# First attention: the diagonal corners of a query block packed into one score tile

## The chip, the cores and the metric

The kernel runs on one core of a Trainium2 chip. The metric is the device time of one execution in microseconds. Before the change it is 1699.83 us, the median of 3 runs (1699.82 to 1701.13).

## The reference, cut to what matters

The program is two transformer layers in a row. The change touches the first attention alone: 2 sequences of 2048 rows, 16 heads of width 16, causal. For each head:

```python
scores = jnp.einsum('bhqd,bhkd->bhqk', q, k) / sqrt(d_k) + mask   # mask: -1e8 above the diagonal
attn = jax.nn.softmax(scores, axis=-1)
out = jnp.einsum('bhqk,bhkd->bhqd', attn, v)
```

The other stages (normalisations, projections, the mixture of experts, the second attention, the ternary feed-forward) are the same before and after.

## The kernel before

`phase_attention` computes the first attention in 8 units: 2 sequences times 4 groups of 4 heads. In a unit the 2048 queries are cut into 4 blocks of 512, taken in the order 2, 0, 3, 1 (`TURN`). For query block q the keys run in tiles of 128: 4q tiles that lie wholly below the diagonal, and 4 diagonal tiles. Diagonal tile d needs only the queries from 128d on, so it is 512, 384, 256 or 128 columns wide. Each tile is one step; a unit has 40 steps.

In a step TensorE first makes the scores of 4 heads (L966, keys as weights, 50 rows; two heads lie in the two halves of the partitions and run at the same time). Each pair of heads is a part of two PSUM banks; there are three such PSUM tiles, `ps_first`, `ps_second` and `ps_third` (`SCORE_BUFS`). ScalarE takes the exponential of one part per instruction (L868) and writes `probs`. For the two narrow diagonal tiles both parts go through one instruction. On the diagonal GpSimd then sets the 128x128 square above the diagonal to zero (L854). At last TensorE multiplies values by probabilities (L983): 17 columns of `V` (16 values and a one, which gives the denominator) are the weights, the probabilities move in full fp32, and the four heads use four column groups of 17 columns each and add into `ps_o`. A full fp32 matmul stands in the trace as two weight loads and two matmuls.

TensorE's queue is written out by hand: the scores run `LEAD` parts (4 or 5) ahead of the step that is weighed. After a block VectorE copies the sums out, TensorE spreads the denominators with two more matmuls into `ps_o` (L996, L997) 3 steps later (5 for block 0, `SPREAD_AFTER`), VectorE copies them (L935, `norm_ok`), divides and splits the result, and SyncE stores it (L787). `ps_o` has two slots; the first weighing of a block waits for `norm_ok` of the block before the last one. SyncE also brings the queries and keys of unit u+2 (`load`, L565 to L566) once unit u is scored, and moves expert weights in between (L803, L809).

Of the kernel before, what the change touches and what calls it, by code (L numbers as in the profile page):

```python
# [8 lines left out]
F32 = mybir.dt.float32  # L9
F32R = mybir.dt.float32r  # L10
BF16 = mybir.dt.bfloat16
# [5 lines left out]
P = 128  # L17
# [4 lines left out]
TB = 4  # L22
# [690 lines left out]
def phase_attention(k):  # L713
# [7 lines left out]
    TILE_LIST = [(s, t, max(0, (t - TB * TURN[s]) * P)) for s in range(SLICES) for t in range(TB * (TURN[s] + 1))]  # L721
    NT = len(TILE_LIST)
    LAST = [max(g for g, (at, _, _) in enumerate(TILE_LIST) if at == s) for s in range(SLICES)]
    DIAG = [g for g, (s, t, _) in enumerate(TILE_LIST) if t >= TB * TURN[s]]
    STEPS = [(u, g) for u in range(UNITS) for g in range(NT)]
    SCORE_BUFS, PROB_BUFS = 3, 4
    LEAD = {0: 4, P: 4, 2 * P: 5, 3 * P: 4}

    SCORES, END = [], []
    for at, (_, g) in enumerate(STEPS):  # L730
        SCORES += [(at, p) for p in (((0, 1),) if TILE_LIST[g][2] >= 2 * P else ((0,), (1,)))]
        END.append(len(SCORES))
    SPREAD_AFTER = [5 if q == 0 else 3 for q in TURN]
# [4 lines left out]
    with ExitStack() as mem:  # L738
# [6 lines left out]
        probs = sb("probs", [P, PROB_BUFS, HG, BT], F32)  # L745
# [3 lines left out]
        result = sb("attention_result", [P, BT], F32)  # L749
# [17 lines left out]

        ones_in, pick_ok, zero_ok, scores_ok, exp_ok, mask_ok, pv_ok, sums_ok, picked_ok, norm_ok, result_ok = sems(
# [5 lines left out]
        with nc.Block() as block:  # L774

            def score_block(s, parts, off):

                if len(parts) == 1:
                    return ps_s[s % SCORE_BUFS][:, :, off:BT]
                return ps_s[s % SCORE_BUFS][:, :, 0:2 * (BT - off)].rearrange("p h (m c) -> p m h c", m=2)  # L780
# [15 lines left out]
            def _(sp):  # L796
# [14 lines left out]

                wait_parts(sp, k, BLOCKS)
                load_ones(sp, io, K[1], ones_in)
                for c in chunks_of(0, LONG[0]):
                    load_chunk(c)
                load(sp, 1, 1)
                for u in range(UNITS):
                    g, b = group_and_batch(u)
                    for s, q in enumerate(TURN):
# [11 lines left out]
                        if u == UNITS - 1 and s == 1:  # L831
# [11 lines left out]
            def _(pool):  # L843
                pool.memset(pick_f32[:, :, :], 0.0).then_inc(pick_ok, 1)
# [3 lines left out]
                for at, (u, g) in enumerate(STEPS):  # L848
                    if g in DIAG:
                        off = TILE_LIST[g][2]  # L850
                        block_of = probs[:, at % PROB_BUFS, :, off:off + P]
                        pool.wait_ge(exp_ok, END[at])

                        pool.affine_select(out=block_of, in_=block_of, compare_op=ALU.is_ge, fill=0.0, base=0,  # L854
                                           pattern=[[0, HG], [1, P]], channel_multiplier=-1).then_inc(mask_ok, 1)

            @block.scalar
            def _(act):
                for s, (at, parts) in enumerate(SCORES):
                    u, g = STEPS[at]  # L860
                    off = TILE_LIST[g][2]
                    if at >= PROB_BUFS and parts[0] == 0:
                        act.wait_ge(pv_ok, at - PROB_BUFS + 1)
                    out = probs[:, at % PROB_BUFS, 2 * parts[0]:2 * parts[-1] + 2, off:BT]
                    if len(parts) == 2:
                        out = out.rearrange("p (m h) c -> p m h c", m=2)
                    act.wait_ge(scores_ok, s + 1)
                    act.activation(out, score_block(s, parts, off), ACT.Exp).then_inc(exp_ok, 1)  # L868
# [11 lines left out]
            def _(dve):  # L880
# [3 lines left out]
                dve.tensor_copy(pick[:, :, :], pick_f32[:, :, :]).then_inc(pick_ok, 1)  # L884
                def split_chunk(c):
# [9 lines left out]
                def last_result():  # L895
# [14 lines left out]
                    dve.tensor_tensor(result[:, :], sums[:, s % 2], ps_s[2][:, 0], ALU.mult).then_inc(norm_ok, 1)  # L910
                    dve.wait_ge(norm_ok, 4 * n + 4)
                    dve.wait_ge(stored[s % 2], 16 * ROWS_OUT * (n // 2))
                    dve.tensor_copy(out_hi[:, s % 2], result[:, :]).then_inc(norm_ok, 1)
                    dve.wait_ge(norm_ok, 4 * n + 5)
                    dve.tensor_tensor(out_lo[:, s % 2], result[:, :], out_hi[:, s % 2].bitcast(F32), ALU.subtract
                                      ).then_inc(result_ok, 1)

                for u in range(UNITS):
                    for s in range(SLICES):
# [19 lines left out]
                        dve.tensor_tensor(result[:, :], sums[:, s % 2], inv[:, :], ALU.mult).then_inc(norm_ok, 1)  # L939
# [3 lines left out]
                        dve.tensor_copy(out_hi[:, s % 2], result[:, :]).then_inc(norm_ok, 1)  # L943
                        dve.wait_ge(norm_ok, 4 * n + 4)
                        dve.tensor_tensor(out_lo[:, s % 2], result[:, :], out_hi[:, s % 2].bitcast(F32), ALU.subtract
# [3 lines left out]
            def _(pe):  # L949
                pe.wait_ge(zero_ok, 1)  # L950

                def scores(s):
                    at, parts = SCORES[s]
                    u, g = STEPS[at]
                    j = u % 2
                    turn, t, off = TILE_LIST[g]
                    q = TURN[turn]
                    if g == 0 and parts[0] == 0:
# [5 lines left out]
                    out = score_block(s, parts, off)  # L964
                    for p, h in itertools.product(parts, range(2)):
                        last = pe.matmul(out[:, p, h] if len(parts) == 2 else out[:, h],  # L966
# [1582 lines left out]
```

## Time and profile before

| what | value |
|---|---|
| median of 3 runs | 1699.83 us |
| span of the profiled execution | 1699.4 us, granted TensorE clock 0.969 in the mean |
| busy over the whole span | PE 93%, DVE 55%, ACT 55%, POOL 26% |
| first attention, first to last exponential | 102.7 to 611.0 us |
| exponentials in it (L868) | 576 instructions, 591 us of summed durations |

The times of the runs contain 0.4 us that the span does not. Busy times on TensorE count the pipeline's latency, so two instructions that follow each other overlap in them, and ScalarE's durations overlap in the same way. What an instruction or a group really takes of its engine is read from its start to the start of the next one while the engine has no pause.

### The profile page before, as it was taken

The numbers are of one execution on the slowest core, as the hardware profiler recorded it, in microseconds if no ns is written. First come the engines' busy times: TensorE is split into PE (matmuls) and PEld (weight loads), VectorE is DVE, ScalarE is ACT, GpSimd is POOL, SyncE is SP. The second block draws the span as 40 slices with busy tenths as digits, with TensorE's granted clock in tenths as the row PEclk, the third lists the DMA queues.
The fourth block names the chain that finished last, engine by engine and source line by source line (L and its number), as shares of the span: only waits on it lengthen the run. The fifth ranks groups of instructions, "written<-read, shape, count | busy, mean of one in ns | idle before, by whom it ended". The sixth has DMA issues, their size and how long they took to land. (4 is left out here: it accounts for less than half of the span.)

```text
span 1699.4 us, 30767 instructions
## 1 busy us (share of the span) xinstructions
PE 1587.1 (93%) x10259; PEld 1103.2 (65%) x10260; DVE 939.6 (55%) x1843; ACT 941.8 (55%) x1458; POOL 442.3 (26%) x496
## 2 busy tenths in 40 slices
PE   6989999999999979999799999999579988997998
PEld 5833333333333348888578888888468977996887
DVE  6726656666545557788433333333356655756785
ACT  5779999999999954444122222222243344343332
POOL 0101121121121114656222222222333013002665
PEclk9989999999999989999899999999789998998999
DMA  7892856856724158224711111111402020000001
GB/s 236 216 252 91 193 163 144 197 161 143 168 37 70 24 174 321 76 72 155 263 54 50 49 49 53 47 52 52 139 25 75 1 75 1 1 1 4 26 31 44
DMA packets 88103, 169.40 MB, mean 100 GB/s; under 512 B 13588, under 2 KB 47892, under 8 KB 84852
## 3 DMA queue, kind: packets, MB, share of 16 engines
q1 hardware_dynamic: 80716, 146.83, 30.6%
q0 software_dynamic: 7152, 21.01, 3.8%
q8 instruction: 67, 1.10, 0.3%
q14 instruction: 40, 0.33, 0.1%
q10 hardware_dynamic: 128, 0.13, 0.1%
HBM read 96.67 MB, written 71.26 MB: 99 GB/s over the span
## 5 line engine op out<-in xcount | busy, mean ns | idle before, releaser
L983 PE MATMUL ps_o<-probs,V 128*17 128x512 f32 (+3 forms) x2560 | 293.4, 536 | 1.4 <-POOL probs L854 1.2
L868 ACT ACTIVATE probs<-ps_third 128x1024 f32<-128x1024 f32 x192 | 200.5, 1044 | 1.1 <-PE ps_third L966 1.1
L868 ACT ACTIVATE probs<-ps_second 128x1024 f32<-128x1024 f32 (+1 forms) x192 | 199.9, 1041 | 1.3 <-PE ps_second L966 0.5
L854 POOL TENSOR_SCALAR_AFFINE_SELECT probs<-probs 128x512 f32<-128x512 f32 x128 | 91.4, 727 | 419.1 <-ACT probs L868 418.9
L868 ACT ACTIVATE probs<-ps_first 128x1024 f32<-128x1024 f32 (+1 forms) x192 | 189.7, 988 | 2.0 <-PE ps_first L966 1.5
L1750 DVE COPY slot_hT<-ps_hT 128x512 f32<-128x512 f32 x71 | 49.1, 692 | 195.5 <-PE ps_hT L1792 195.5
L1800 PE MATMUL ps_slot_y<-we_out,slot_hT 128*128 x568 | 134.9, 380 | 2.5 <-issue 1.7
L2320 POOL TENSOR_TENSOR h_lo<-h,h_hi 128x512 fp32r<-128x512 f32 x64 | 89.5, 1415 | 177.8 <-DVE h L2362 177.8
L2199 ACT ACTIVATE probs<-ps_s,neg_row_max 128x512 f32<-128x512 f32 (+2 forms) x80 | 49.3, 624 | 120.0 <-DVE neg_row_max L2147 120.0
L1711 POOL DMA_INDIRECT routed_rows<-slot_y,home_row x71 | 69.3, 976 | 171.5 <-ACT slot_y L1730 166.8
L1800 PEld LDWEIGHTS ps_slot_y<-we_out,slot_hT 128*128 128x128 f32 x568 | 102.5, 190 | 14.7 <-issue 3.7
L937 DVE RECIPROCAL inv_denominator<-inv_denominator 128x512 f32<-128x512 f32 x31 | 103.9, 3353 | 1.1
L983 PEld LDWEIGHTS ps_o<-probs,V 128*17 128x17 f32 x2560 | 45.0, 95 | 82.7 <-issue 58.5
L1725 ACT ACTIVATE slot_xT_hi<-ps_xT 128x256 fp32r<-128x256 f32 x71 | 27.2, 383 | 118.4 <-PE ps_xT L1779 118.4
L1730 ACT ACTIVATE slot_y<-ps_slot_y 128x256 f32<-128x256 f32 x71 | 27.2, 383 | 106.8 <-PE ps_slot_y L1800 106.8
L142 PE MATMUL ps_o<-v_hi,pT_hi 128*128 128x256 f32 x272 | 81.2, 298 | 2.2 <-DVE pT_lo L2152 2.0
L1735 ACT ACTIVATE slot_silu<-ps_slot_mid 128x512 f32<-128x512 f32 x71 | 42.5, 599 | 71.1 <-PE ps_slot_mid L144 71.1
L1761 DVE TENSOR_TENSOR slot_h<-slot_silu,ps_slot_gated 128x512 f32<-128x512 f32 x71 | 48.8, 688 | 57.2 <-PE ps_slot_gated L144 57.2
L143 PE MATMUL ps_o<-v_lo,pT_hi 128*128 128x256 f32 x272 | 77.6, 285 | 0.0
L144 PE MATMUL ps_o<-v_hi,pT_lo 128*128 128x256 f32 x272 | 77.6, 285 | 0.0
L2336 ACT ACTIVATE h_hi<-ps_h,b_columns 128x512 fp32r<-128x512 f32 x64 | 43.2, 687 | 60.3 <-PE ps_h L2412 60.1
L935 DVE COPY inv_denominator<-ps_o 128x512 f32<-128x512 f32 x31 | 21.5, 692 | 97.9 <-PE ps_o L997 97.9
(318 smaller groups left out, 4195.9 us busy)
## 6 DMA issues: line engine op xcount, KB each, us to landing
weight_parts<-weight_hi SPq DMA_DIRECT2D x20, 512.0 KB, 4.4
weight_parts<-weight_lo SPq DMA_DIRECT2D x20, 512.0 KB, 5.1
we_hi<-weight_parts SPq DMA_DIRECT2D x19, 512.0 KB, 5.7
we_lo<-weight_parts SPq DMA_DIRECT2D x19, 512.0 KB, 12.7
slot_rows<-slots_in SPq DMA_DIRECT2D x71, 128.5 KB, 2.0
qk_parts<-qk_hi SPq DMA_DIRECT2D x32, 256.0 KB, 4.6
qk_parts<-qk_lo SPq DMA_DIRECT2D x32, 256.0 KB, 5.7
we_hi<-attended_parts SPq DMA_DIRECT2D x16, 512.0 KB, 7.5
```

What stands on the lines that cost most here:

```text
L142: pe.matmul(out, lh, rh, start=start, stop=False)
L143: pe.matmul(out, lh, rl, start=False, stop=False)
L144: return pe.matmul(out, ll, rh, start=False, stop=stop)
L854: pool.affine_select(out=block_of, in_=block_of, compare_op=ALU.is_ge, fill=0.0, base=0, pattern=[[0, HG], [1, P]], channel_multiplier=-1) ...
L868: act.activation(out, score_block(s, parts, off), ACT.Exp).then_inc(exp_ok, 1)
L937: dve.reciprocal(inv[:, :], inv[:, :]).then_inc(norm_ok, 1)
L983: last = pe.matmul(ps_o[32 * h:32 * h + DH + 1, s % 2, off:BT], k["V"][:, group, SEQ_TILES * b + t, h, :], probs[:, at % PROB_BUFS, h, off ...
L1711: pool.indirect_dma_start(out=io["routed"], out_offset=bass.IndirectOffsetOnAxis(ap=home[:, j], axis=0), in_=y[:, j, :], in_offset=None).t ...
L1750: dve.tensor_copy(hT[:, :, :], ps_h[:, :, :]).then_inc(hT_ok, 1)
L1800: last = pe.matmul(ps_y[:, :], hT[:, f], wo[:, bass.ds(e, 1), f, :], start=(f == 0), stop=(f == FC - 1))
L2199: act.activation(probs[:, q % 2, g * P:(g + m) * P], ps_s[:, g * P:(g + m) * P], ACT.Exp, bias=neg_top[:, q:q + 1], accum_out=chunk_total[ ...
L2320: pool.tensor_tensor(h_lo[:, j, f], h[:, f % 2], h_hi[:, j, f].bitcast(F32), ALU.subtract).then_inc(lo_ok, 1)
```

## The change

The four diagonal tiles of a query block become three steps. Let H be 64. Every diagonal 128x128 square has a top left 64x64 corner (first 64 keys, first 64 queries of the tile). The step "outer" holds tiles 0 and 3 without their corners (448 and 64 columns), the step "inner" tiles 1 and 2 without theirs (320 and 192 columns); both are 512 columns for each head. The third step, "corners", puts the 4 tiles x 4 heads = 16 corners into one score tile: one pair of heads in partitions 0 to 63, the other in 64 to 127, so 2 banks x 256 columns. Its scores are 16 matmuls in full fp32 with 64 weights and 64 moving columns, after 4 bf16 matmuls (64 x 256) that put the mask into PSUM. Its weighing is 16 fp32 matmuls of 64 columns whose weights are a new tile, `corner_V`: the values of a tile's first 64 keys, for one pair of heads in the lower and for the other in the upper partitions, zeros elsewhere.

`probs` is cut finer (8 slots of one part in place of 4 slots of a step, the same size), GpSimd masks 64x64 squares of two heads, `result` is dropped and `inv` is used in its place. `corner_V` holds one unit; SyncE fills it by two DMAs from `V` (64 partitions, runs of 136 bytes), and issues them for unit u+1 when unit u is weighed, ahead of the load of unit u+2, whose own wait for the scores goes away.

```diff
+    SPANS = {WHOLE: ((None, 0, BT, 0),),
+             "outer": ((0, H, BT - H, 0), (3, 3 * P + H, H, BT - H)),
+             "inner": ((1, P + H, BT - P - H, 0), (2, 2 * P + H, BT - 2 * P - H, BT - P - H))}
...
-    SCORE_BUFS, PROB_BUFS = 3, 4
-    LEAD = {0: 4, P: 4, 2 * P: 5, 3 * P: 4}
+    SCORE_BUFS, PROB_BUFS = 3, 8
+    LEAD = {WHOLE: 4, "outer": 4, "inner": 4, CORNERS: 5}
...
+                    if u + 1 < UNITS:
+                        sp.wait_ge(pv_ok, NT * (u + 1))
+                        load_corner_values(u + 1)
                     if u + 2 < UNITS:
-                        sp.wait_ge(scores_ok, END[NT * (u + 1) - 1])
                         load(sp, u + 2, u % 2)
...
+                    if kind == CORNERS:
...
+                        for p, h in itertools.product(range(2), range(2)):
+                            rows = slice(HALF * h, HALF * h + H)
+                            pe.matmul(out[H * p:H * p + H, h, 0:TB * H].rearrange("p (d c) -> p d c", c=H), corner_mask[rows, :],
+                                      corner_ident[rows, :, :], start=True, stop=False)
+                        for d, p, h in itertools.product(range(TB), range(2), range(2)):
+                            t0 = q * BT + d * P
+                            last = pe.matmul(out[H * p:H * p + H, h, H * d:H * d + H],
+                                             K[j][HALF * h:HALF * h + USED_ROWS, p, t0:t0 + H].bitcast(F32),
+                                             Q[j][HALF * h:HALF * h + USED_ROWS, p, t0:t0 + H].bitcast(F32), start=False, stop=(d == TB - 1))
...
+                    if kind == CORNERS:
+                        if g == LAST[0]:
+                            pe.wait_ge(corner_in, 32 * (u + 1))
+                        slot = probs[:, (END[at] - 1) % PROB_BUFS]
+                        for d, h in itertools.product(range(TB), range(HG)):
+                            last = pe.matmul(ps_o[32 * h:32 * h + DH + 1, s % 2, P * d:P * d + H],
+                                             corner_V[:, TB * TURN[s] + d, h, :], slot[:, h % 2, H * d:H * d + H],
+                                             start=False, stop=(d == TB - 1))
```

TensorE's queue in the first unit, from the spread of block 2 (the unit's first) to the first weighing of block 3 (its third). Before:

```order
L996 MATMUL ps_o<-weighted_hi,denominator_pick 128x512 [waits attention_sums_ok,attention_pick_ok]
L997 MATMUL ps_o<-weighted_lo,denominator_pick 128x512
L983 MATMUL ps_o<-probs,V 17x128 [waits attention_mask_ok,attention_exp_ok]
L983 MATMUL ps_o<-probs,V 17x128 x3
L966 MATMUL ps_third<-Q_even,K_even 128x512 [waits attention_exp_ok]
L966 MATMUL ps_third<-Q_even,K_even 128x512
L966 MATMUL ps_first<-Q_even,K_even 128x512 [waits attention_exp_ok]
L966 MATMUL ps_first<-Q_even,K_even 128x512
L983 MATMUL ps_o<-probs,V 17x512 [waits attention_exp_ok,attention_norm_ok]
```

The same place in the changed kernel, with the weighing of block 0's corners ahead of it (L1034) and whole tiles at L1012 and L1041:

```order
L1034 MATMUL ps_o<-probs,corner_V 17x64 [waits attention_exp_ok]
L1034 MATMUL ps_o<-probs,corner_V 17x64 x15
L1053 MATMUL ps_o<-weighted_hi,denominator_pick 128x512 [waits attention_sums_ok,attention_pick_ok]
L1054 MATMUL ps_o<-weighted_lo,denominator_pick 128x512
L1012 MATMUL ps_second<-Q_even,K_even 128x512 [waits attention_exp_ok]
L1012 MATMUL ps_second<-Q_even,K_even 128x512
L1041 MATMUL ps_o<-probs,V 17x512 [waits attention_exp_ok,attention_norm_ok]
```

Between the spread and the weighing that waits for its copy (`attention_norm_ok`) stood one narrow weighing and two parts of scores; now one part of scores stands there, since block 0 has one step less.

SyncE's queue at the end of the first unit, from its last block's result on. Before:

```order
L787 DMA attended_parts<-attention_hi 16x512 [waits attention_result_ok]
L787 DMA attended_parts<-attention_hi 16x512 x3
L787 DMA attended_parts<-attention_lo 16x512 x4
L565 DMA Q_even<-qk_parts 32x2x2048 [waits attention_scores_ok]
L566 DMA Q_even<-qk_parts 16x2x2048
```

Now:

```order
L803 DMA attended_parts<-attention_hi 16x512 [waits attention_result_ok]
L803 DMA attended_parts<-attention_hi 16x512 x3
L803 DMA attended_parts<-attention_lo 16x512 x4
L834 DMA corner_V<-V 64x16x34 [waits attention_pv_ok]
L834 DMA corner_V<-V 64x16x34
L565 DMA Q_even<-qk_parts 32x2x2048
L566 DMA Q_even<-qk_parts 16x2x2048
```

The two corner loads stand behind the eight stores of the old unit's last block and ahead of the ten DMAs of the load.

## Rows read from the trace of the kernel before

**Rows 1.** Engines in a stretch: us; busy us of PE, PEld, DVE, ACT, POOL; clock; DMA.

```profile
240.00:280.00 40.00, 39.49 (x304) 12.34 (x304) 25.53 (x25) 39.52 (x46) 7.46 (x9) 1.00 0.94 233
```

**Rows 2.** Instructions of L868 on one PSUM tile: durations in ns, first and last start.

```profile
L868 ACT ACTIVATE probs<-ps_first x192: 592/1032/1127, 102.7 to 608.6; 128x1024 f32<-128x1024 f32 x136, 128x768 f32<-128x768 f32 x32, 128x512 f32<-128x512 f32 x24
```

**Rows 3.** Timeline of ScalarE in the first unit: start, us, instruction, count.

```profile
121.09 0.93 ACT L868 ACTIVATE probs<-ps_first 128x768 f32<-128x768 f32 x1
...
121.78 0.94 ACT L868 ACTIVATE probs<-ps_second 128x768 f32<-128x768 f32 x1
...
128.14 0.64 ACT L868 ACTIVATE probs<-ps_first 128x512 f32<-128x512 f32 x1
...
128.67 1.02 ACT L868 ACTIVATE probs<-ps_second 128x1024 f32<-128x1024 f32 x1
...
139.61 1.11 ACT L868 ACTIVATE probs<-ps_second 128x1024 f32<-128x1024 f32 x1
...
140.52 1.13 ACT L868 ACTIVATE probs<-ps_third 128x1024 f32<-128x1024 f32 x1
...
141.62 1.02 ACT L868 ACTIVATE probs<-ps_first 128x1024 f32<-128x1024 f32 x1
```

**Rows 4.** Timeline of TensorE in the first unit's diagonal steps.

```profile
121.80 0.50 PE L966 MATMUL ps_third<-Q_even,K_even 50*128 50x256 f32 x4
...
122.44 1.05 PE L983 MATMUL ps_o<-probs,V 128*17 128x512 f32 x8
...
124.12 0.84 PE L983 MATMUL ps_o<-probs,V 128*17 128x384 f32 x8
...
124.89 0.45 PE L966 MATMUL ps_first<-Q_even,K_even 50*128 50x384 f32 x2
...
125.47 0.84 PE L983 MATMUL ps_o<-probs,V 128*17 128x256 f32 x16
...
126.25 0.50 PE L966 MATMUL ps_third<-Q_even,K_even 50*128 50x256 f32 x4
```

**Rows 5.** Timeline from the spread of block 2 into whole tiles, TensorE and VectorE.

```profile
130.76 0.50 PE L996 MATMUL ps_o<-weighted_hi,denominator_pick 128*128 128x512 f32 x1
...
131.43 0.41 PE L983 MATMUL ps_o<-probs,V 128*17 128x128 f32 x8
131.53 0.69 DVE L935 COPY inv_denominator<-ps_o 128x512 f32<-128x512 f32 x1 [2.91 <-PE ps_o L997]
131.77 0.50 PE L966 MATMUL ps_third<-Q_even,K_even 50*128 50x512 f32 x2
...
132.43 1.05 PE L983 MATMUL ps_o<-probs,V 128*17 128x512 f32 x8
...
133.41 0.50 PE L966 MATMUL ps_second<-Q_even,K_even 50*128 50x512 f32 x2
...
133.75 0.40 PE L966 MATMUL ps_third<-Q_even,K_even 50*128 50x512 f32 x2
...
134.08 1.05 PE L983 MATMUL ps_o<-probs,V 128*17 128x512 f32 x8
```

**Rows 6.** Groups by line: busy us, mean ns of one; weight loads and a small mask.

```profile
L983 PEld LDWEIGHTS ps_o<-probs,V 128*17 128x17 f32 x2560 | 45.0, 95 | 82.7 <-issue 58.5 <-ACT probs L868 15.4 <-DVE inv_denominator L935 2.9
L966 PEld LDWEIGHTS ps_third<-Q_even,K_even 50*128 50x128 f32 x224 | 20.1, 187 | 37.3 <-ACT probs L868 32.8 <-issue 3.4
L846 POOL TENSOR_SCALAR_AFFINE_SELECT denominator_pick_f<-denominator_pick_f 128x128 f32<-128x128 f32 x1 | 0.3, 303 | 0.2 <-POOL denominator_pick_f L844 0.2
```

**Rows 7.** Timeline at the second unit's start: its first exponential, SyncE's issue of the load.

```profile
167.81 1.02 ACT L868 ACTIVATE probs<-ps_first 128x1024 f32<-128x1024 f32 x1
...
187.26 0.42 SPq L565 DMA_DIRECT2D Q_even<-qk_parts  x1
```

**Rows 8.** DMA issues by line: count, KB each, median us from issue to landing.

```profile
attended_parts<-attention_lo SPq DMA_DIRECT2D x124, 32.0 KB, 1.7
K_even<-key_ones POOLq DMA_DIRECT2D x2, 32.0 KB, 19.3
```

More of the change, by code:

```diff
@@ L774, in phase_attention, with width_of @@
         with nc.Block() as block:
[L776 to L780, printed above, removed]
+            def width_of(part):
+                return TB * H if part is None else BT
             def store_result(eng, g, b, s, n):
@@ L810, in store_chunk, with load_corner_values @@
                                      part[:, c % 2, 0:chunk_width(c)].bitcast(F32)).then_inc(part_out[c % 2], 16)
+                def load_corner_values(u):
+                    g, b = group_and_batch(u)
+                    rows = k["V"][0:H, g, SEQ_TILES * b:SEQ_TILES * (b + 1)]
+                    for side in range(2):
+                        heads = slice(2 * side, 2 * side + 2)
+                        sp.dma_start(corner_V[H * side:H * side + H, :, heads, :], rows[:, :, heads, :]).then_inc(corner_in, 16)
                 wait_parts(sp, k, BLOCKS)
                 load_ones(sp, io, K[1], ones_in)
+                sp.wait_ge(corner_ok, 1)
+                load_corner_values(0)
                 for c in chunks_of(0, LONG[0]):
@@ L843, in _ @@
             def _(pool):
+                pool.memset(corner_V[:, :, :, :], 0.0).then_inc(corner_ok, 1)
                 pool.memset(pick_f32[:, :, :], 0.0).then_inc(pick_ok, 1)
@@ L884, in _ @@
                 dve.tensor_copy(pick[:, :, :], pick_f32[:, :, :]).then_inc(pick_ok, 1)
+                for side in range(2):
+                    rows = slice(H * side, H * side + H)
+                    dve.tensor_copy(corner_mask[rows, :], k["causal"][rows, rows]).then_inc(corner_made, 1)
+                    dve.tensor_copy(corner_ident[rows, :, :], k["ident"][rows, rows].unsqueeze(1).to_broadcast([H, TB, H])
+                                    ).then_inc(corner_made, 1)
                 def split_chunk(c):
@@ L952, in scores @@
                 def scores(s):
-                    at, parts = SCORES[s]
+                    at, part = SCORES[s]
                     u, g = STEPS[at]
                     j = u % 2
-                    turn, t, off = TILE_LIST[g]
+                    turn, kind, _ = STEP_LIST[g]
                     q = TURN[turn]
-                    if g == 0 and parts[0] == 0:
+                    if g == 0 and part == 0:
                         pe.wait_ge(loaded[j], 16 * LOADS * (u // 2 + 1))
@@ L963, in scores @@
                         pe.wait_ge(exp_ok, s - SCORE_BUFS + 1)
-                    out = score_block(s, parts, off)
-                    for p, h in itertools.product(parts, range(2)):
-                        last = pe.matmul(out[:, p, h] if len(parts) == 2 else out[:, h],
-                                         K[j][HALF * h:HALF * h + USED_ROWS, p, t * P:(t + 1) * P],
-                                         Q[j][HALF * h:HALF * h + USED_ROWS, p, q * BT + off:(q + 1) * BT],
-                                         start=True, stop=True)
+                    out = ps_s[s % SCORE_BUFS]
+                    if kind == CORNERS:
+                        if at == LAST[0]:
+                            pe.wait_ge(corner_made, 4)
+                        for p, h in itertools.product(range(2), range(2)):
[7 more added lines that the diff above has]
+                                             Q[j][HALF * h:HALF * h + USED_ROWS, p, t0:t0 + H].bitcast(F32), start=False, stop=(d == TB - 1))
+                    else:
+                        for (t, first, width, to), h in itertools.product(spans(g), range(2)):
+                            last = pe.matmul(out[:, h, to:to + width],
+                                             K[j][HALF * h:HALF * h + USED_ROWS, part, t * P:(t + 1) * P],
+                                             Q[j][HALF * h:HALF * h + USED_ROWS, part, q * BT + first:q * BT + first + width],
+                                             start=True, stop=True)
                     last.then_inc(scores_ok, 1)
@@ L1027, in _ @@
                     if at < len(STEPS):
[L1028 removed]
+                        for s in range(scored, min(END[at] + LEAD[STEP_LIST[STEPS[at][1]][1]], len(SCORES))):
                             scores(s)
```

93 lines of the change are left out of this document (53 added, 40 removed).

## Prediction

> **What bounds the kernel now.** I read the first attention alone, since nothing else is touched. In a stretch of it ScalarE and TensorE are both busy all the time, at a granted clock of 1.00 [rows 1], so busy shares do not say which of the two sets the pace; start to start times do. A unit has 72 exponentials; the rows of one PSUM tile hold every third of them, and from its first to its last start 573 exponentials take 505.9 us [rows 2], 0.883 us each, 63.6 us for a unit.
>
> ScalarE: an exponential of 1024 columns holds it 0.91 us (139.61 to 140.52), of 768 columns 0.69 (121.09 to 121.78), of 512 columns 0.53 (128.14 to 128.67) [rows 3]. A unit has 24 whole tiles, 48 parts x 0.905 = 43.4 us, and four diagonals of 2 x 0.905 + 2 x 0.69 + 0.905 + 0.53 = 4.63, together 61.9 us.
>
> TensorE: a weighing of 512 columns takes 0.98 us from start to start, the two score parts 0.34 and 0.33 [rows 5]: 1.65 a whole step against ScalarE's 1.81. The weighing of 384 columns takes 0.77, of 256 and 128 together 0.78 [rows 4], of 128 alone 0.34 [rows 5]; so a weighing costs 0.13 us and (0.98 - 0.34)/384 = 1.67 ns a column. Scores of a diagonal: two parts of 512, 0.67; two of 384, 0.58; 256 and 128 in four pairs of matmuls, 0.64 [rows 4]. A diagonal is then 0.67 + 0.58 + 0.64 + 0.98 + 0.77 + 0.55 + 0.34 = 4.5 us, and a spread 0.67 (130.76 to 131.43) [rows 5]. A unit: 24 x 1.65 + 4 x 4.5 + 4 x 0.67 = 60.3 us.
>
> So ScalarE is the bound by 1.6 us a unit, 3%, and TensorE is right behind it. In the diagonals there is no gap on it. How little slack it has shows at the spread in whole tiles: its 0.67 us make one exponential wait 0.2 us (140.52 to 141.62, 1.10 for 0.91) [rows 3]; the scores are about 0.46 us ahead and no more.
>
> **What ScalarE gains.** The diagonal becomes four exponentials of 1024 and one of 512: 4 x 0.905 + 0.53 = 4.15 us, 0.48 less. A unit needs 64 x 0.905 + 4 x 0.53 = 60.0 us, 1.9 less; over 8 units 15 us. That is all there is to win.
>
> **What TensorE pays.** Columns of weighing stay the same: 1280 a head before, 448 + 64 + 320 + 192 + 4 x 64 = 1280 now, because the corner weighing goes through all 128 partitions with half its weights zero. The matmuls double, 16 to 32 a diagonal, and those of the scores go from 16 to 36. By the rows:
> - Scores of outer and inner: each 1024 columns in four pairs. The four pairs of 256 and 128 took 0.64 for 768; 256 more at 2.4 GHz are 0.11: 0.75 each.
> - Weighing outer and inner: 0.13 + 512 x 1.67 ns = 0.98 each. A second set of weights in one weighing cost nothing in the row of 256 and 128 (0.78 against 0.13 + 384 x 1.67 ns = 0.77) [rows 4], but 64 columns are shorter than any seen: I take 1.0, up to 1.05.
> - Corner scores, not in the trace: at least 64 x 4 columns at 1.67 ns, 0.43, the mask's 256 columns, 0.11, and 0.2 to fill and drain: 0.75. At most each of eight passes shows its weight load, of 64 weights between the 95 ns of 17 and the 187 of 128 [rows 6], 8 x 0.14 + 0.3 = 1.4. I take 0.9, nearer the low end, because in the 256 and 128 row the loads are hidden.
> - Corner weighing: at least 0.13 + 256 x 1.67 ns = 0.56; at most 0.13 + 8 x 0.095 = 0.89 if each pass waits for a load [rows 6]. I take 0.7.
>
> Sum 0.75 + 0.75 + 0.9 + 1.0 + 1.0 + 0.7 = 5.1 us a diagonal (4.75 to 6.0), 0.6 more than now and 0.95 more than ScalarE's 4.15.
>
> **A wait that moves.** The first weighing of block 3 waits for VectorE's copy of block 2's spread. Today the copy ends at 132.22 and the weighing starts at 132.43, 1.67 us after the spread began, with one narrow weighing and two parts of scores in between (0.34 + 0.34 + 0.33), so TensorE hardly waits [rows 5]. Now only one part of scores stands between: 0.67 + 0.33 = 1.0, so TensorE stands 0.67 us once a unit, right after two diagonals in a row, where it is latest. Queued behind it are the scores that ScalarE waits for.
>
> **How the waits add up in a unit.** ScalarE waits for what TensorE is late beyond 0.46 us. Blocks 2 and 0: 2 x 0.95 + 0.67 spread + 0.67 stand - 0.46 = 2.8. Block 3 after twelve whole steps: 0.95 - 0.46 = 0.5. Block 1: four whole steps give back 4 x 0.16, which its predecessor's spread eats, so 0.95. Two spreads in whole steps, 0.2 each: 0.4. Together 4.65 on top of 60.0. The same count today gives 0.2 for each of the four spreads, 0.8 on top of 61.9; the measured 63.6 has 0.9 more that I do not explain and keep. The difference is (60.0 + 4.65) - (61.9 + 0.8) = +1.95 us a unit, +15.6 us for 8 units.
>
> **Edits that cost nothing or little.** GpSimd now masks 8 small squares a diagonal; one of 128 columns takes 0.30 us [rows 6], 2.4 us of a 4 to 5 us diagonal, and half of it lies under the second part's exponential; if it didn't, 0.3 to 0.6 us of the wait ahead of a weighing would be covered by the 4 parts of lead. VectorE's four small copies and the memset come once. The finer slots of `probs` hold as much as before. On SyncE the load of unit u+2 comes two issues later, 0.9 us of a unit's 60; the first unit's chunk loads too.
>
> The corner load is the tight one. It is issued where the load stood, 187.26, which is 19.45 us after the unit's first exponential [rows 7]; the second of the two is out at 188.2. Small DMAs land 1.7 us after issue on this queue [rows 8], so about 189.9. It is wanted at the weighing of block 2's corners: 20 parts x 0.905 + 0.53 = 18.6 us after the first exponential ends the corner exponential, and a weighing follows its exponential by about 2 us (one of 128 columns starts at 131.43, its exponential ended at 128.67, with a spread between) [rows 3, 5]; with TensorE's lateness 189.0. The wait is between 0 (the weighing may come later still) and 1.3 us, 7 times: 0 to 9 us. I take nothing, as TensorE's lateness and the wait are the same lateness.
>
> **The rivals.**
> - ScalarE stays the bound and the gain arrives. Then every unit is shorter by 1.9 us, 15 us: 1684. It needs a diagonal on TensorE of about 4.2 us, under today's 4.5, or scores that run further ahead than 0.46 us. For it: the fp32 columns are the same and the two halves of the corner tile could run fully side by side. Against it: the bound of streaming alone gives 4.75.
> - It cancels out: the diagonal at its low end. 4.75 in the count above gives 2.1 + 0.15 + 0.6 + 0.4 = 3.25, +0.55 a unit, +4 us; without the 0.67 stand, within 3 us of before: 1697 to 1703.
> - The corner values come late. If they queue as long as the worst small load did (19.3 us behind large ones [rows 8]) the wait is up to 16 us a unit; at a third of that, 4 us beyond what I counted, 7 x 4 = 28 on top: 1743. Against it: at 187.26 nothing but stores is ahead of them.
> - Weight loads are not hidden behind a matmul on the same rows. Then 12 passes of short weighing pay 95 ns each and 8 of corner scores 140 ns: 2.25 us a diagonal, 72 us: 1787. The trace speaks against it: the weighing of 128 columns takes 0.34 us with two passes of 0.107, so no room for two loads of 95 ns and the 0.13 [rows 5, 6]. The Trainium skill, "TensorE: Matmul & The Clock Gate", Part 3, states that LDWEIGHTS overlaps with running matmuls only when the row group differs, which would give this case; that row disagrees.
>
> **How the numbers follow.** The span is 1699.4 us and 0.4 lie around it; the sum of 15.6 goes on 1699.8, the median of the runs: 1715.4, told as 1715. High end of the diagonal, 6.0: 4.5 + 1.4 + 1.85 + 0.4 = 8.15 against 4.65, 3.5 a unit, 28 us more: 1743. Chances: forecast 0.55, late corner values 0.09, loads not hidden 0.03, gain 0.18, cancelled 0.15. The measurement tells 0.2%, 3.4 us, from no change. So faster 0.18, same 0.15, slower 0.67. The range leaves out the loads rival and the gain rival where it comes nearly whole, but takes in a part of it (a diagonal between 4.2 and 4.75 us), and goes from 1688 to 1743.
>
> **What would show it.** Right: gaps of ScalarE in the diagonal steps that end with TensorE's scores, about 4 to 5 us a unit; exponentials fewer by 32 and 1024 columns at 0.905 as before; a diagonal on TensorE near 5.1 us from first outer to last corner weighing; the first weighing of block 3 standing about 0.7 us for VectorE's copy; no wait of more than a microsecond for `corner_V`. Wrong: corner groups of 0.75 and 0.56 us with no gap on ScalarE (then the gain is there), or a weighing that waits for a DMA (then the load's place decides).

## The result, and the profile after

The changed kernel takes 1723.5 us (median of 4 runs, 1714.05 to 1735.26), the kernel before 1700.48 beside it: a ratio of 1.0127, 95% interval 1.0097 to 1.0157. The forecast of 1715 with its range of 1688 to 1743 holds the time, but several of its terms were wrong, and it came this near by luck: a term that was too high stands in for two that were taken as nothing. The profiled execution has a span of 1720.5 us, 21.1 more than before. Of these 18.7 are there when the last exponential of the first attention starts (629.1 against 610.4 us); the other 2.4 lie behind it and I did not follow them.

The same stretch as [rows 1], the exponentials of one PSUM tile as in [rows 2], and the DMA row that stands where [rows 8] stood:

```profile
240.00:280.00 40.00, 38.76 (x434) 14.41 (x430) 25.78 (x27) 37.87 (x43) 6.65 (x16) 1.00 0.86 187
```

```profile
L895 ACT ACTIVATE probs<-ps_first x182: 591/1043/1194, 103.5 to 629.1; 128x1024 f32<-128x1024 f32 x171, 128x512 f32<-128x512 f32 x11
```

```profile
corner_V<-V SPq DMA_DIRECT2D x16, 136.0 KB, 3.4
```

The last exponential before the change is one of the third PSUM tile:

```profile
L868 ACT ACTIVATE probs<-ps_third x192: 593/1058/1192, 104.5 to 610.4; 128x1024 f32<-128x1024 f32 x176, 128x768 f32<-128x768 f32 x8, 128x512 f32<-128x512 f32 x8
```

TensorE has 434 matmuls in the 40 us for 304, and ScalarE now has gaps. From the first start to the last there are 543 intervals in 525.6 us, 0.968 each; a unit of 68 exponentials is 65.8 us, for 63.6. The 32 fewer exponentials are there, with the pace that was taken: 0.91 us for 1024 columns, 0.47 for 512. So ScalarE's own work fell to 59.7 us a unit, 17 us less in all, and its waits (each start to start less that pace) rose from 13.4 to 48.5 us in the attention: +35 - 17 = +18.

Timeline of the second unit in the changed kernel, around the two diagonals in a row (TensorE's matmuls, ScalarE's waits, VectorE's copy, SyncE's corner load; in brackets the idle time ahead of an instruction and what ended it):

```profile
187.68 0.30 PE L1003 MATMUL ps_second<-corner_ident,corner_mask 64*64 64x256 bf16 x4
187.81 0.64 PE L1007 MATMUL ps_second<-Q_odd,K_odd 50*64 50x64 f32 x32
...
188.38 0.51 PE L1012 MATMUL ps_third<-Q_odd,K_odd 50*128 50x448 f32 x4
...
188.82 1.06 PE L1041 MATMUL ps_o<-probs,V 128*17 128x448 f32 x16
...
189.74 1.31 SPq L834 DMA_DIRECT2D corner_V<-V  x2
...
189.81 0.50 PE L1012 MATMUL ps_first<-Q_odd,K_odd 50*128 50x448 f32 x4
...
190.14 0.48 PE L1012 MATMUL ps_second<-Q_odd,K_odd 50*128 50x320 f32 x4
...
190.96 1.06 PE L1041 MATMUL ps_o<-probs,V 128*17 128x320 f32 x16 [0.33 <-POOL probs L885]
...
191.95 0.51 PE L1012 MATMUL ps_third<-Q_odd,K_odd 50*128 50x320 f32 x4
...
192.38 0.30 PE L1003 MATMUL ps_first<-corner_ident,corner_mask 64*64 64x256 bf16 x4
...
193.98 0.64 PE L1034 MATMUL ps_o<-probs,corner_V 128*17 128x64 f32 x32 [0.83 <-DMA corner_V<-V]
...
194.56 0.49 PE L1012 MATMUL ps_second<-Q_odd,K_odd 50*128 50x512 f32 x2
...
195.15 1.03 ACT L895 ACTIVATE probs<-ps_second 128x1024 f32<-128x1024 f32 x1 [1.09 <-PE ps_second L1012]
...
196.57 1.02 ACT L895 ACTIVATE probs<-ps_third 128x1024 f32<-128x1024 f32 x1 [0.39 <-PE ps_third L1012]
...
198.28 0.64 PE L1034 MATMUL ps_o<-probs,corner_V 128*17 128x64 f32 x32
...
198.85 0.50 PE L1053 MATMUL ps_o<-weighted_hi,denominator_pick 128*128 128x512 f32 x1
...
199.52 0.50 PE L1012 MATMUL ps_first<-Q_odd,K_odd 50*128 50x512 f32 x2
199.62 0.69 DVE L968 COPY inv_denominator<-ps_o 128x512 f32<-128x512 f32 x1 [3.06 <-PE ps_o L1054]
...
200.37 1.05 PE L1041 MATMUL ps_o<-probs,V 128*17 128x512 f32 x8 [0.35 <-DVE inv_denominator L968]
...
201.95 1.02 ACT L895 ACTIVATE probs<-ps_second 128x1024 f32<-128x1024 f32 x1 [0.69 <-PE ps_second L1012]
```

Read TensorE from start to start, as in [rows 4, 5]: corner scores 187.68 to 188.38, 0.70; outer scores 0.44 and 0.33, inner 0.43 and 0.33; outer weighing 188.82 to 189.81 and inner 190.96 to 191.95, 0.99 each; corner weighing 198.28 to 198.85, 0.57. A diagonal is 0.77 + 0.76 + 0.70 + 0.99 + 0.99 + 0.57 = 4.78 us. Then see what holds it up: at 193.98 the corner values, at 200.37 VectorE's copy, at 190.96 the masks. The table of waits of TensorE over the attention has these, and one kind more:

```profile
PE ps_o L1034 <- DMA corner_V<-V: 7.3, 7, 1.5
...
PE ps_third L1012 <- issue: 3.5, 1, 3.5
PE ps_o L1041 <- DVE inv_denominator L968: 2.8, 8, 0.4
PE ps_o L1041 <- POOL probs L885: 1.8, 5, 0.6
PE ps_o L1034 <- issue: 1.0, 1, 1.0
PE ps_second L1007 <- issue: 0.9, 1, 0.9
```

Columns: total us, times, longest. In the kernel before, behind its first instruction, the same table holds 1.2 us for GpSimd's masks and 0.3 for an exponential. The new kind is "issue": TensorE stands and no semaphore ends it, 5.4 us in three gaps. The longest case, in the fifth unit, and the granted clock there (columns as in [rows 1]):

```profile
395.11 0.50 PE L1012 MATMUL ps_second<-Q_even,K_even 50*128 50x512 f32 x2
...
399.06 0.79 PE L1012 MATMUL ps_third<-Q_even,K_even 50*128 50x512 f32 x2 [3.45 <-issue]
...
399.79 1.91 PE L1041 MATMUL ps_o<-probs,V 128*17 128x512 f32 x8
```

```profile
397.00:399.00 2.00, 0.00 (x0) 0.00 (x0) 1.90 (x4) 0.00 (x0) 0.00 (x0) 0.50 1.09 225
...
401.00:403.00 2.00, 2.00 (x12) 0.65 (x12) 0.16 (x1) 0.48 (x1) 0.00 (x0) 0.50 0.73 152
403.00:405.00 2.00, 2.00 (x16) 0.43 (x12) 0.00 (x0) 1.74 (x3) 0.00 (x0) 0.86 1.18 184
```

The engine stood 3.45 us; the granted clock was 0.50, the 1.2 GHz level, from 397 to 403, and the weighing behind the gap took 1.91 us for 1.05.

### The profile page after: what moved, and what is told of

Its sections match the earlier page's. It is cut to its first block and busy times, and to the rows that moved or that the text cites. A ratio compares the mean times of both kernels' runs of the same rounds, so it can differ in the third digit from the quotient of the medians.

```text
span 1720.5 us, 35347 instructions
## 1 busy us (share of the span) xinstructions
PE 1593.4 (93%) x12435; PEld 1134.3 (66%) x12436; DVE 929.3 (54%) x1847; ACT 931.2 (54%) x1426; POOL 435.0 (25%) x625
## 5 line engine op out<-in xcount | busy, mean ns | idle before, releaser
L1041 PE MATMUL ps_o<-probs,V 128*17 128x512 f32 (+4 forms) x2560 | 272.6, 516 | 4.6 <-DVE inv_denominator L968 2.8
L895 ACT ACTIVATE probs<-ps_third 128x1024 f32<-128x1024 f32 (+1 forms) x181 | 188.2, 1040 | 12.0 <-PE ps_third L1012 11.8
L885 POOL TENSOR_SCALAR_AFFINE_SELECT probs<-probs 128x128 f32<-128x128 f32 x256 | 81.5, 345 | 445.2 <-ACT probs L895 444.9
L895 ACT ACTIVATE probs<-ps_second 128x1024 f32<-128x1024 f32 (+1 forms) x181 | 187.7, 1037 | 11.1 <-PE ps_second L1012 9.9
L1041 PEld LDWEIGHTS ps_o<-probs,V 128*17 128x17 f32 x2560 | 49.1, 96 | 99.6 <-issue 75.0
L961 DVE COPY weighted<-ps_o 128x512 f32<-128x512 f32 x31 | 21.4, 689 | 102.7 <-PE ps_o L1034 102.7
## 6 DMA issues: line engine op xcount, KB each, us to landing
we_lo<-weight_parts SPq DMA_DIRECT2D x19, 512.0 KB, 13.4
```

Source lines behind the costliest of these rows:

```text
L895: act.activation(probs[:, s % PROB_BUFS, :, 0:width], ps_s[s % SCORE_BUFS][:, :, 0:width], ACT.Exp).then_inc(exp_ok, 1)
L1041: last = pe.matmul(ps_o[32 * h:32 * h + DH + 1, s % 2, first:first + width], k["V"][:, group, SEQ_TILES * b + t, h, :], slot, start=(g == ...
```

## The experiments

The theory after the first trace had three parts: **A**, corner values that come late, 7.3 us of waits; **B**, TensorE late where two packed diagonals stand one behind the other (its own 4.78 us against ScalarE's 4.1, the spread, VectorE's copy); **C**, the gaps without a semaphore. The rival to all was the forecast's: TensorE is the bound through its matmuls alone, and waits only show where it is late. Every ratio below is to the kernel before, measured beside it; the runs of before had medians of 1699.7 to 1701.7 us.

**The same kernel again**, to see how far its time and its gaps repeat; no edit.

> The changed kernel once more, on the chip of the next three. Theory (TensorE is late in the diagonals, and on top of that it now and then stands for several microseconds with no semaphore to wait for, as 3.45 us at 395.6 in the first trace): the times spread again by 10 us or more around 1722, and the number and place of such long gaps differ between the two traces. Rival (the spread is noise of that chip, not of this kernel): times within 3 us of each other, like those of the kernel before.

1725.18 us (1721.36 to 1738.66, 6 runs), ratio 1.0122 (1.0097 to 1.0147). The waits for corner values repeat (6.3 us), the copy's too (2.8). The gaps without a semaphore do not: 12.5 us here against 5.4, most of them in other units, with the profiled span at 1736.6 against 1720.5.

```profile
PE ps_o L1041 <- issue: 4.9, 2, 3.4
PE ps_third L1012 <- issue: 3.2, 1, 3.2
...
PE ps_second L1012 <- issue: 2.2, 1, 2.2
PE ps_second L1007 <- issue: 2.2, 1, 2.2
```

The six runs lie within 17 us, the 13 of the kernel before within 8. That part C makes the wider spread fits these two traces; they do not show that nothing else adds to it.

**Corner load earlier** (all kernels named early or mixed have it): SyncE issues it once the unit is weighed, ahead of the stores of its last block.

```diff
                         last = u == UNITS - 1 and s == SLICES - 1
+                        if s == SLICES - 1 and u + 1 < UNITS:
+                            sp.wait_ge(pv_ok, NT * (u + 1))
+                            load_corner_values(u + 1)
                         sp.wait_ge(result_ok, SLICES * u + s + 1)
...
-                    if u + 1 < UNITS:
-                        sp.wait_ge(pv_ok, NT * (u + 1))
-                        load_corner_values(u + 1)
```

> The corner values of unit u+1 are loaded as soon as unit u is weighed, ahead of the result of its last block, some 17 us earlier; nothing else differs. Theory (the seven waits for corner_V, 0.6 to 1.5 us each, 7.0 us in all, fall on a TensorE that is already late, so they count in full): 7 to 9 us less than the changed kernel, about 1714, and no gap that a DMA of corner_V ends. Rival (the wait hides other lateness, such as the mask or the exponential of the corners, which takes its place): less than 3 us gained, with the gaps still there and ended by something else.

1715.28 us (1711.48 to 1718.4), ratio 1.0086 (1.006 to 1.0113): 8 to 10 us less. SyncE's issue stands at 185.60 in the second unit, and no wait for the corner values is left. Part A holds, and its price is nearly the whole of its wait: what TensorE loses there it hardly gets back. The units say so more sharply than the runs, which lie within 7 us. Call a unit clean when TensorE neither stands without a semaphore in it nor waits there for corner values, sums or, by more than 0.5 us, masks. From first exponential to first exponential the shortest clean unit inside the attention now takes 63.42 us, against 63.17 in the kernel before. The sixth unit of the changed kernel, whose only other difference is 1.30 us of waiting for corner values, takes 64.56: 1.14 us more. ScalarE at the two ends of a clean unit, first with the early load, then in the kernel before:

```profile
171.32 1.02 ACT L895 ACTIVATE probs<-ps_third 128x1024 f32<-128x1024 f32 x1
...
234.74 1.02 ACT L895 ACTIVATE probs<-ps_second 128x1024 f32<-128x1024 f32 x1
```

```profile
421.51 1.02 ACT L868 ACTIVATE probs<-ps_first 128x1024 f32<-128x1024 f32 x1
...
484.68 1.02 ACT L868 ACTIVATE probs<-ps_first 128x1024 f32<-128x1024 f32 x1
```

What is left of the loss lies mostly in part C. A gap costs more than it lasts: the seventh unit, with a gap of 3.41 us, takes 68.94, 5.5 us over a clean one. Unit by unit, the attention in this trace is 12.5 us longer than in the kernel before, and 10.5 of these are in the three units that have a gap.

**Block 2's spread one step earlier**, so that VectorE's copy lies under the corner weighing; on the changed kernel, then with the early load.

```diff
-    SPREAD_AFTER = [5 if q == 0 else 3 for q in TURN]
+    SPREAD_AFTER = [5 if q == 0 else 2 if q == 2 else 3 for q in TURN]
```

> The denominators of block 2 are spread after 2 steps in place of 3, so block 0's corner weighing stands between the spread and the weighing that waits for VectorE's copy. Theory (TensorE stands 0.5 us a unit there, ScalarE 0.84): 4 to 7 us less than the changed kernel, about 1718, and no gap that the copy ends. Rival (the time that the spread takes is only moved, and TensorE is as late as before at the next exponential): within 2 us of it.

> Early corner load, and the spread of block 2 after two steps in place of three, so that VectorE's copy lies under the corner weighing. Theory (TensorE is behind in the two diagonals whatever stands first; the standing of block 3's first weighing only takes the place of a wait that comes a few parts earlier): ScalarE's waits in a clean unit stay at 3.3 to 3.6 us and the time within 3 us of the kernel with the early load alone, 1712 to 1718. Rival (the standing costs what it lasts): 0.35 to 0.8 us less a unit, 3 to 6 us, 1708 to 1712.

1723.38 us (ratio 1.0132, 1.0102 to 1.0162) and 1712.23 (1.0076, 1.0046 to 1.0106). The wait for the copy is gone from both tables, yet with the early load a clean unit only falls from 63.42 to between 63.17 and 63.36 us: ScalarE now waits 0.49 us three parts earlier, in place of 0.84. The ratios without this edit are 1.0122 and 1.0086, so no gain stands clear of the runs' spread. The forecast's stand of TensorE is where it was named, but taking it away gives back 0.25 us a unit at most.

**Corner products left out.** With the early load; the 16 matmuls of keys and queries and 12 of the 16 corner weighings are not done, all exponentials are.

```diff
-                        for d, p, h in itertools.product(range(TB), range(2), range(2)):
...
-                        for d, h in itertools.product(range(TB), range(HG)):
+                        for d, h in itertools.product(range(1), range(HG)):
```

> Like the kernel with the early corner load, but the corner step leaves out the products of queries and keys in its scores (only the mask is written) and three of the four tiles in its weighing; ScalarE's work is unchanged. Theory (TensorE is the bound of the diagonals): TensorE saves about 0.45 + 0.33 = 0.8 us a diagonal, 25 us over 32, falls under ScalarE's 4.15, and the time goes to ScalarE's floor, 1684 to 1692, less than the kernel before. Rival (something else holds the diagonals back, such as ScalarE's own instructions or the masks): less than 8 us under the early load alone.

1703.26 us (1698.13 to 1712.12, 10 runs), ratio 1.0015 (0.9996 to 1.0034): 12 us less than with them, not the 20 to 30 expected. Two things came together. The attention has no gap without a semaphore any more, and a clean unit takes 61.33 us (429.60 to 490.93), 1.8 under the kernel before: with a light corner the gain that was hoped for does arrive. As clean units have no gap, the 2.1 us by which they are shorter than with the early load are TensorE's own time in the corners: it was the bound there.

```profile
429.60 1.05 ACT L895 ACTIVATE probs<-ps_second 128x1024 f32<-128x1024 f32 x1
...
490.93 1.05 ACT L895 ACTIVATE probs<-ps_first 128x1024 f32<-128x1024 f32 x1
```

But in three early units something else is now late, in the rows of VectorE and of TensorE:

```profile
287.28 0.69 DVE L924 CAST weight_hi<-weight_lo 128x1024 fp32r<-128x1024 f32 x1 [14.01 <-DMA weight_lo<-w_in_e]
```

```profile
294.07 0.80 PE L1048 MATMUL ps_o<-weighted_hi,denominator_pick 128*128 128x512 f32 x1 [4.92 <-DVE weighted_lo L965]
```

VectorE waits for a chunk of expert weights, the sums of block 3 stand behind it, and TensorE waits for these: 11.3 us in three units. Why the chunks come so late here, no run shows.

**VectorE takes the sums first**, the chunk after them; with the early load and all products.

```diff
-                        if s in LONG:
-                            for c in chunks_of(u, s):
-                                split_chunk(c)
...
                                           ).then_inc(sums_ok, 1)
+                        if s in LONG:
+                            for c in chunks_of(u, s):
+                                split_chunk(c)
```

> Like the early corner load, but VectorE makes a block's sums before it splits the block's two weight chunks, where it split them first. In the early kernel's trace TensorE's spread of block 3 waits 0.2 to 0.9 us in three units for sums that stood behind a late chunk. Theory: those three waits vanish, 2 us less, 1713; the gaps without a semaphore stay. Rival (the chunks are then split and stored later and the lateness comes back in the next block): no change or slower.

1718.02 us, ratio 1.0099 (1.0081 to 1.0117). The wait for the sums is gone, and the wait for VectorE's copy grows from 2.8 to 5.1 us: it moves by one place on the same engine. No gain.

**Load of queries and keys later**, behind the next unit's first stores, to see whether the gaps of part C go with it.

```diff
+                        if s == 0 and 1 <= u < UNITS - 1:
+                            load(sp, u + 1, (u + 1) % 2)
...
-                    if u + 2 < UNITS:
-                        load(sp, u + 2, u % 2)
```

> Like the early corner load, and the ten DMAs of the next unit's queries and keys are issued after the unit's first stores and chunk loads, some 16 us later, so they no longer run while blocks 2 and 0 are in their diagonals. In the traces so far TensorE's long gaps without a semaphore (0.8 to 3.5 us) lie in and right behind those diagonals, while the DMA engines are full. Theory A (the dense small instructions use up what TensorE has fetched, and the big load makes the next fetch late): the gaps behind block 0 vanish, time 1704 to 1710, spread under 4 us. Theory B (density alone): gaps stay, time within 4 us of the early load's 1715.

1758.93 us, ratio 1.0345 (1.033 to 1.0361): the time says nothing, since queries and keys are now late (waits of 11.1, 9.7, 8.7 and 2.9 us at the starts of units). Behind block 0 the gaps are gone from the second unit on, and they stand at 378, 530 and 599 us instead, where the load now is in flight.

**Dense instructions alone.** The kernel before, without corners or their load; 7 of the 8 whole tiles of block 2 are weighed in four pieces of 128 columns.

```diff
+                    piece = P if s == 0 and t > 0 and g not in DIAG else BT - off
+                    for first in range(off, BT, piece):
```

> The kernel before, with the weighing of seven of block 2's eight whole tiles cut into four pieces of 128 columns each: the same columns and the same ScalarE work, but 4 times the weighing instructions there, 448 more weight loads and 448 more matmuls a unit's first block than 32 each a step would be (128 in place of 32 instructions a tile), without any corner or extra DMA. Theory A or B (TensorE's instructions arrive too slowly where they are dense): gaps of 1 us and more that no semaphore ends appear in block 2's whole tiles, times spread by more than 5 us, median 5 to 25 us above the kernel before. Rival (the gaps come from the corner loads or the tile mode of the corners): no such gap, within 3 us of the kernel before.

1707.62 us (1705.89 to 1713.34), ratio 1.0044 (1.0029 to 1.0059). Between the pieces a gap without a semaphore appears in a kernel that had none:

```profile
120.76 0.39 PE L985 MATMUL ps_o<-probs,V 128*17 128x128 f32 x2
124.49 1.90 PE L985 MATMUL ps_o<-probs,V 128*17 128x128 f32 x30 [3.34 <-issue]
```

So the corners are not needed for part C: here short matmuls in a row were enough, in one of the eight units of one trace. What TensorE stands for can be looked for in the DMA queues. The table of DMA queues over the attention, before and then after:

```profile
q8 instruction: 31, 0.51, 0.5%
```

```profile
q8 instruction: 47, 0.77, 0.7%
```

The columns are packets, MB and share: 16 more packets of instructions in the same stretch. In the 5 us around the gap at 395.61 there is one of them, and the ordinary transfers hold the DMA engines 96.6% of the time:

```profile
q1 hardware_dynamic: 127, 0.78, 96.6%
q8 instruction: 1, 0.02, 2.3%
```

That one starts at 395.8 and takes 1.83 us, where the median of the 47 is 1.19. In the repeated kernel gaps start at 334.3, 406.3 and 477.9 us, and packets of this queue start at 334.4, 406.3 and 476.1. The Trainium skill, "Advanced Engine Details and Errata", section "ISA Cache", states cache lines of 16 KB, 256 instructions. The traces agree: each of these packets is 16 KB, and from the first to the last exponential there are 7758 weight loads and matmuls of TensorE for 31 packets before, 12030 for 47 after, and 250 to 258 for one packet in all fourteen traces.

So this queue brings TensorE's instructions. The single packets of all traces say more: ten traces have gaps without a semaphore, 30 in all, and each of the 30 ends 1.3 to 2.0 us after a packet of this queue has ended, though a packet comes only every 11 to 13 us. TensorE stood for its own instructions. Why they came too late is argued and not shown: the kernel before has packets as slow (1.9 us at 324.2 and at 334.5) and no gap, so a slow packet alone is not enough, and no run here delays or hastens one.

**Packing only some blocks.** All with the early load; the other blocks keep the four plain diagonal steps. Blocks 3 and 1 (their diagonals stand between whole tiles), blocks 2 and 0 (two diagonals in a row), and blocks 2, 3 and 1.

```diff
+    PACKED = (3, 1)
...
-                 for kind, t in [(WHOLE, t) for t in range(TB * TURN[s])] + [("outer", 0), ("inner", 0), (CORNERS, 0)]]
+                 for kind, t in [(WHOLE, t) for t in range(TB * TURN[s])] + (PACKED_STEPS if TURN[s] in PACKED else PLAIN_STEPS)]
```

> The early corner load with only blocks 3 and 1 packed; blocks 2 and 0 have their four plain diagonal steps as in the kernel before. Theory (two engines near balance: a packed diagonal takes 0.48 us from ScalarE and gives 0.28 to TensorE, and only a diagonal that whole steps precede can use it): ScalarE 60.9 us a unit, TensorE 60.9, waits of 1.3 us as before: 1 us a unit less than before, about 1692, and no gaps without a semaphore since two dense diagonals no longer follow each other. Rival (any packed diagonal makes TensorE late, in proportion): half of the early kernel's loss, about 1707.

> The other half of the packing: blocks 2 and 0, whose diagonals stand one behind the other, are packed; blocks 3 and 1, whose diagonals stand between whole tiles, keep the four plain diagonal steps; the corner load is early. Theory (TensorE is late where two dense diagonals meet, and a gap without a semaphore comes where instructions are dense): ScalarE's own work is 61.9 - 0.96 = 60.9 us a unit, and the waits of a clean unit behind the two diagonals (0.25 + 0.5 + 0.85 in the kernel with all four packed) stay, with 1.2 to 1.3 of waits elsewhere: 63.7 us against 63.2 before, 4 us over 8 units, and one to three gaps in the two diagonals, 1 to 5 us: 1704 to 1709. Rival (each packed diagonal costs TensorE the same wherever it stands): a unit of 62.5 us as with blocks 3 and 1, no gaps: 1700 to 1702.

> Blocks 2, 3 and 1 packed, block 0, which follows directly behind block 2, with the four plain diagonal steps; early corner load. ScalarE's own work falls by 0.48 us a unit against the kernel with blocks 3 and 1 packed. Theory (TensorE pays where diagonals meet): block 2's packed diagonal leaves it 0.6 us late, block 0's plain one gives back only 0.1, and block 2's spread of 0.67 comes before any whole tile, so 0.7 to 0.9 of waits come back: a clean unit 62.7 to 63.0 us, 1702 to 1706. Rival (only two dense diagonals in a row cost): a clean unit 62.0 to 62.2, 3 us less than with blocks 3 and 1: 1696 to 1699.

| packed blocks | clean unit, us | time, us | ratio (95%) |
|---|---|---|---|
| none (kernel before) | 63.17 | 1699.7 to 1701.7 | 1 |
| 3, 1 | 62.56 | 1701.87 | 1.0013 (1.0001 to 1.0025) |
| 3, 1, on another chip | 62.57 | 1703.8 | 1.0026 (1.0012 to 1.0041) |
| 2, 0 | 63.80 | 1709.78 | 1.005 (1.0035 to 1.0066) |
| 2, 3, 1 | 62.58 | 1706.93 | 1.004 (1.0023 to 1.0057) |
| all four | 63.42 | 1715.28 | 1.0086 (1.006 to 1.0113) |

The clean units are read as above, here for blocks 3 and 1 (62.56) and then for blocks 2 and 0 (63.80):

```profile
422.34 1.02 ACT L912 ACTIVATE probs<-ps_third 128x1024 f32<-128x1024 f32 x1
...
484.90 1.02 ACT L912 ACTIVATE probs<-ps_first 128x1024 f32<-128x1024 f32 x1
```

```profile
234.47 1.02 ACT L912 ACTIVATE probs<-ps_third 128x1024 f32<-128x1024 f32 x1
...
298.27 1.02 ACT L912 ACTIVATE probs<-ps_first 128x1024 f32<-128x1024 f32 x1
```

ScalarE has the same work in both, and the difference is 1.24 us a unit (the longest clean units are 62.83 and 63.89, and 63.37 in the kernel before): packed diagonals between whole tiles win 0.3 us each, two in a row lose 0.3 each. Part B holds, against the rival that a packed diagonal costs the same wherever it stands. The three blocks fall between theory and rival (62.7 to 63.0, 62.0 to 62.2), and do not decide between them; their first unit has a gap of 3.0 us. Beside the other rows they tell where the loss comes in: block 2 added to 3 and 1 leaves the clean unit as it was (62.56, then 62.58), though ScalarE has 0.48 us less to do, and block 0 added right behind it costs 0.84 us (63.42). With blocks 3 and 1 the 0.6 us a unit does not become a gain: block 3's spread waits for VectorE's sums, 1.72 us at 354.44 in one run and 3.9 in four units of the other, and the last exponential starts at 609.6 and 610.2 us against 610.4.

> Blocks 3 and 1 packed, a second time, as the partner of the kernel with three packed blocks on the same chip. Theory and rival alike: clean units of 62.5 us and no gap without a semaphore in the attention; 1697 to 1702, the spread coming from single waits of block 3's spread for VectorE's sums.

1703.8 us, above the 1697 to 1702 expected; the clean units and the missing gaps are as expected, and the waits for the sums are 3.9 us.

No version here beats the kernel before.

## Why the prediction came out as it did

**What bounds.** Right in kind: TensorE became the bound where two diagonals meet, and ScalarE's gaps there end with TensorE's scores. The 4.65 us of waits foretold for a unit are 4.5 to 6.9 in the changed kernel (10.3 with the long gap). But 4.65 went with a diagonal of 5.1 and corner values in time, and neither came. With the early load a clean unit waits 3.7 us (63.42 less 59.7); the forecast's own count with the measured diagonal gives 3.3, so the count was near and its inputs were not.

**What ScalarE gains.** Right: 17 us measured for 15; an exponential of 512 columns takes 0.47 rather than 0.53.

**What TensorE pays.** Mis-sized. Outer and inner came as said (0.77, 0.76, 0.99, 0.99 for 0.75, 0.75, 1.0, 1.0). The corner scores took 0.70, not 0.9, and lie under their own lower bound of 0.75, in which the 0.2 us to fill and drain came from no row (0.70 less 0.43 and 0.11 leaves 0.16); the corner weighing took 0.57, its lower bound, not 0.7. The diagonal is 4.78, not 5.1. I chose values above the low ends although the row I named showed hidden loads; the row was right. The second rival, with 4.75, had +0.55 us a unit; the clean units with the early load show +0.25 (63.42 for 63.17), 2 us in all. That rival's mechanism was the true one for the matmuls; that the time still was 1715 there comes mostly from part C.

**A wait that moves.** Named in the right place, foretold as 0.67 us of standing. TensorE's gap is 0.35; from the scores at 199.52 to the weighing is 0.85 for 0.33, 0.52 lost; ScalarE waits 0.69 two parts later. The step is right, but not additive: without it more than half of ScalarE's wait there comes back three parts earlier.

**The corner load.** The step that failed. I bounded the wait by 0 and 1.3 us, 7 times, and took nothing, "as TensorE's lateness and the wait are the same lateness". Measured: 7 waits of 0.6 to 1.5 us, 7.3 in all, and 8 to 10 us gone when the load is earlier. Two numbers were off. The load of 136 KB in short runs took 3.4 us to land, where I used the 1.7 of stores of 32 KB; and the lateness is not shared, since TensorE has nothing to do while it stands and is the bound just then. The rival of late corner values (4 us each) was too high by a factor of four.

**The masks.** "Nothing or little" was 1.8 us in 5 waits, 1.2 before: as said.

**Weight loads.** Hidden. 32 loads of a median 98 ns go with the corner weighing of 0.57 us:

```profile
L1034 PEld LDWEIGHTS ps_o<-probs,corner_V x1024: 92/98/134, 127.7 to 631.0; 128*17 128x17 f32 x171
```

The 32 matmuls use four column groups, so that is 8 passes of 71 ns, less than one load. The Trainium skill, "TensorE: Matmul & The Clock Gate", Part 3, section "The mechanism", states in one sentence that a load overlaps with running matmuls only when the row group differs, and in another that a load for the background weight buffer is pulled ahead as well. All these loads use the same 128 rows: the measurement speaks against the first sentence here and does not contradict the second.

**What was not foreseen.** The gaps without a semaphore: 5.4 and 12.5 us in the two traces of this kernel, with the low clock behind the long ones. No term or rival held them, and the doubled count of matmuls, which I had worked out, was weighed only for its streaming time. That the sum of 15.6 came near 18.7 is luck: it had an excess of about 11 us for the corner groups (the 1.95 a unit less the 0.55 that goes with 4.75) in place of 8 to 10 for the corner load and 5 or more for the gaps.

## What to carry to other kernels

Before packing work to unload one engine, read start to start how far behind the next engine is, and do it only where that engine has slack: here the same packing wins 0.3 us between whole tiles and loses 0.3 us where two diagonals meet. A load that lands close to its use, on the engine that is about to be the bound, costs nearly its whole wait, so price it by the nearest row of its own shape and issue it at the earliest point its buffer allows. And count instructions, not columns alone: doubling the short matmuls can open gaps that no semaphore explains.

## What the hardware showed that was not expected

TensorE stood up to 3.45 us with no semaphore to wait for, 5.4 and 12.5 us in two traces of one kernel and mostly at different places, and one such gap of 3.34 us came without any corner, among short matmuls. All 30 gaps in ten traces ended 1.3 to 2.0 us after a 16 KB packet of TensorE's instructions. During such a gap the granted clock fell to 0.50 and a weighing behind it took 1.91 us for 1.05. Eight passes of 64 columns in full fp32, each with new weights on the same rows, took 0.57 us.
